# Hidden activations turned by DMA and first rounded on ScalarE, the second bias added on GpSimd, and a changed load order and last tiles, in a one-core block of attention, retention and a quantised feed-forward

### What does this kernel compute?

```python
x = x + xattn(layernorm(x), ctx, ctx, mask)     # 16 heads; 257 keys for each of the 32 sequences
x = x + retention(layernorm(x))                 # causal decay, layernorm of its result, swish gate, Wo
x = x + ffn(layernorm(x))

def bitlinear(x, W, b):                         # both layers of ffn: 512 -> 2048, gelu, 2048 -> 512
    w_scale = clip(mean(abs(W)), EPS, None)
    Wq = clip(round(W / w_scale), -1, 1) * w_scale
    x_scale = clip(max(abs(x), axis=-1), EPS, None)
    xq = clip(round(x * (127 / x_scale)), -128, 127) * (x_scale / 127)
    return xq @ Wq.T + b
```

### What does the change do?

The change has five parts.

*Middle.* For tiles 0 to 5 (`TURNED = T - 2`) the transposes of the rounded activations go from PE to two transposing DMAs per tile, issued by SP (`turn_hidden` in SP's program), which write `hqT` directly; ACT's `keep_hidden` goes with them. `feed_down` waits for the DMAs. SP's loop of stores is written out around them: the store of tile t-1 follows the DMAs of tile t. The first rounding pass moves from DVE to ACT (`round_hidden`, with ROUND as the bias); DVE keeps the second (`limit_hidden`) and runs `measure_tokens(t+1)` ahead of it.

*Second bias.* `b2` is added to the tile of X by POOL (`add_second_bias`, which waits for `y_scaled`, the end of L1212), and `add_forward` becomes one DVE pass where it was two.

*Opening.* SP waits for w_xq's landing before it issues the last two loads of X.

*Last tiles.* In `tail(7)` PE feeds the first half of `feed_down(5)` ahead of `turn_quantised(6)` and turns the retained tile after one quarter of `feed_up(6)`, into bank 1. After it, `turn_hidden(5)` is gone; tiles 6 and 7 still turn on PE. DVE and ACT take the steps of tiles 5, 6 and 7 in another order: ACT's `gated_high(7)` stands ahead of the last Gelu of tile 6, DVE's `add_forward(5)` ahead of `add_retained(7)`, its passes over tile 6 behind `measure_normed(7)`.

*Very end.* Of tile 7's first rounding pass DVE takes one half and ACT the other; of its turned halves ACT copies one and DVE the other.

```diff
+TURNED = T - 2
 ...
+    staged_ready(sp, 0)
 ...
-    with sp.Fori(0, T) as t:
+
+    def turn_hidden(t):
+
+        if later(t):
+            sp.wait_ge(ffn_projected, t)
+        for half in range(2):
+            sp.wait_ge(h_ready, 2 * t + 1 + half)
+            sp.dma_start_transpose(hqT[:, half * FC // 2:(half + 1) * FC // 2, :],
+                                   hq[:, half * FF // 2:(half + 1) * FF // 2]).then_inc(hT_landed[half], 16)
+
+    def store(t):
 ...
+    for t in range(TURNED):
+        turn_hidden(t)
+        if t:
+            store(t - 1)
+    with sp.Fori(TURNED - 1, T) as t:
+        store(t)
 ...
-        if down and more:
-            pe.wait_ge(hT_kept, 2 * (t - 2) + 2)
 ...
-    def turn_retained(t, fed):
+    def turn_retained(t, fed, to=7):
         if later(fed):
-            pe.wait_ge(ffn_biased, fed)
+            pe.wait_ge(out_ready, fed)
 ...
-            last = pe.transpose(bank[7][:, c * P:(c + 1) * P], rT_sb[:, c, :], idf[:, :])
+            last = pe.transpose(bank[to][:, c * P:(c + 1) * P], rT_sb[:, c, :], idf[:, :])
 ...
     def feed_down(t, chunks=range(FC), to=7):
         for f in chunks:
             if f % (FC // 2) == 0:
-                pe.wait_ge(hT_kept, 2 * t + 1 + f // (FC // 2))
+                if isinstance(t, int) and t >= TURNED:
+                    if t == T - 1 and f:
+                        pe.wait_ge(hT_kept_late, 1)
+                    else:
+                        pe.wait_ge(hT_kept, 2 * (t - TURNED) + 1 + f // (FC // 2))
+                else:
+                    pe.wait_ge(hT_landed[f // (FC // 2)], 16 * t + 16)
 ...
-        if down and more:
-            turn_hidden(t - 2)
 ...
-        if down and more:
-            feed_down(t - 2)
+        if down:
+            feed_down(t - 2, range(FC) if more else range(FC // 2))
 ...
-        if back:
-            feed_up(t - 1, (0, 1))
-        turn_retained(t, 0 if not down else t - 1 if more else t - 2)
-        if back:
-            feed_up(t - 1, (2, 3))
+        if more:
+            if back:
+                feed_up(t - 1, (0, 1))
+            turn_retained(t, t - 1 if down else 0)
+            if back:
+                feed_up(t - 1, (2, 3))
+        else:
+            feed_up(t - 1, (0,))
+            turn_retained(t, 0, 1)
+            feed_up(t - 1, (1, 2, 3))
 ...
-    pe.wait_ge(h_biased, 4 * (T - 2) + 2)
-    turn_hidden(T - 3)
-    pe.wait_ge(r_scaled, T)
-    feed_down(T - 3, range(FC // 2))
 ...
-    project_gated(T - 1, 1, False)
+    project_gated(T - 1, 0, False)
 ...
-    feed_down(T - 2, range(FC // 2, 3 * FC // 4), 2)
     pe.wait_ge(h_biased, 4 * (T - 1))
+    pe.wait_ge(hT_kept, 2)
     feed_up(T - 1, range(4))
-    feed_down(T - 2, range(3 * FC // 4, FC), 2)
+    feed_down(T - 2, range(FC // 2, FC), 2)
     turn_hidden(T - 1)
-    pe.wait_ge(ffn_biased, T - 2)
+    pe.wait_ge(out_ready, T - 2)
 ...
+    def round_hidden(t, half, scales=h_quant):
+        act.wait_ge(h_step, 4 * t + 4)
+        part = h_sb[:, half * FF // 2:(half + 1) * FF // 2]
+        act.activation(part, part, ACT.Identity, bias=rounding[:, :], scale=scales[:, 2:3]).then_inc(h_rounded, 1)
+
     def gated_high(t):
 ...
     def keep_hidden(t, half):
-        act.wait_ge(h_turned, 2 * t + half + 1)
+        act.wait_ge(h_turned, 2 * (t - TURNED) + half + 1)
 ...
+        if down:
+            round_hidden(t - 2, 0)
+            round_hidden(t - 2, 1)
 ...
-        if down and more:
-            keep_hidden(t - 2, 0)
-            keep_hidden(t - 2, 1)
 ...
-    keep_hidden(T - 3, 0)
-    keep_hidden(T - 3, 1)
     activate_hidden(T - 2, 2)
+    gated_high(T - 1)
     activate_hidden(T - 2, 3)
-    gated_high(T - 1)
+    round_hidden(T - 2, 0, last_quant)
+    round_hidden(T - 2, 1, last_quant)
 ...
+    round_hidden(T - 1, 1, h_quant)
     keep_hidden(T - 1, 0)
-    keep_hidden(T - 1, 1)
 ...
+    def add_second_bias(t):
+
+        pool.wait_ge(y_scaled, t + 1)
+        at = X[:, bass.ds(t, 1), :].rearrange("p t d -> p (t d)")
+        pool.tensor_tensor(at, at, row_b2[:, :], ALU.add).then_inc(b2_added, 1)
+
     def deviations(t):
 ...
+        add_second_bias(t - 1)
 ...
     with pool.Fori(1, T - 1) as t:
 ...
+    add_second_bias(T - 2)
 ...
+    add_second_bias(T - 1)
 ...
-    def quantise_hidden(t, half, scales=h_quant):
+    def limit_hidden(t, half, rounded=None):
         part = slice(half * FF // 2, (half + 1) * FF // 2)
-        dve.tensor_scalar(h_sb[:, part], h_sb[:, part], scales[:, 2:3], ROUND, ALU.mult, ALU.add).then_inc(h_rounded, 1)
-        dve.wait_ge(h_rounded, 2 * t + half + 1)
+        dve.wait_ge(*(rounded or (h_rounded, 2 * t + half + 1)))
+        if half == 0 and isinstance(t, int) and t == T - 1:
+            dve.wait_ge(h_turned, 2)
+        elif half == 0 and later(t):
+            dve.wait_ge(hT_landed[0], 16 * t)
+            dve.wait_ge(hT_landed[1], 16 * t)
 ...
-    def scale_retained(t):
+    def scale_retained(t, place=7):
 ...
-        moments_of(bank[7][:, :], r_norm, r_stats, r_moments, t + 1, 6)
+        moments_of(bank[place][:, :], r_norm, r_stats, r_moments, t + 1, 6)
         dve.wait_ge(r_moments, t + 1)
-        dve.scalar_tensor_tensor(out=r_sb[:, :], in0=bank[7][:, :], scalar=r_norm[1][:, 0, 0:1],
+        dve.scalar_tensor_tensor(out=r_sb[:, :], in0=bank[place][:, :], scalar=r_norm[1][:, 0, 0:1],
 ...
-    def add_forward(t, part=h_sb[:, 0:D], scales=h_quant, place=7):
+    def add_forward(t, scales=h_quant, place=7):
 ...
-        dve.scalar_tensor_tensor(out=part, in0=bank[place][:, :], scalar=scales[:, 3:4],
-                                 in1=row_b2[:, :], op0=ALU.mult, op1=ALU.add).then_inc(ffn_biased, 1)
-        dve.wait_ge(ffn_biased, t + 1)
-        dve.tensor_tensor(tile(t), tile(t), part, ALU.add).then_inc(out_ready, 1)
+        dve.wait_ge(b2_added, t + 1)
+        dve.scalar_tensor_tensor(out=tile(t), in0=bank[place][:, :], scalar=scales[:, 3:4],
+                                 in1=tile(t), op0=ALU.mult, op1=ALU.add).then_inc(out_ready, 1)
 ...
-        if down:
-            quantise_hidden(t - 2, 0)
-            quantise_hidden(t - 2, 1)
 ...
+        if down:
+            limit_hidden(t - 2, 0)
+            limit_hidden(t - 2, 1)
 ...
+    scale_retained(T - 1, 1)
     bias_hidden(T - 2, 1)
-    scale_retained(T - 1)
 ...
-    measure_part(T - 2, 0, 4)
-    measure_part(T - 2, 1, 4)
     gated_low(T - 1)
-    measure_part(T - 2, 2, 4)
-    measure_part(T - 2, 3, 4)
+    for n in range(4):
+        measure_part(T - 2, n, 4)
     scale_hidden(T - 2, 4, 2 * (T - 2) + 4, last_quant)
-    dve.wait_ge(h_turned, 2 * (T - 2))
-    quantise_hidden(T - 2, 0, last_quant)
-    add_retained(T - 1, 1)
+    add_forward(T - 3)
+    add_retained(T - 1, 0)
     measure_normed(T - 1)
-    quantise_hidden(T - 2, 1, last_quant)
+    limit_hidden(T - 2, 0)
+    limit_hidden(T - 2, 1)
     quantise_tokens(T - 1)
-    add_forward(T - 3, part=r_sb[:, :])
 ...
-    quantise_hidden(T - 1, 0)
-    quantise_hidden(T - 1, 1)
-    add_forward(T - 2, part=r_sb[:, :], scales=last_quant, place=2)
-    add_forward(T - 1, part=r_sb[:, :])
+    first = h_sb[:, 0:FF // 2]
+    dve.tensor_scalar(first, first, h_quant[:, 2:3], ROUND, ALU.mult, ALU.add).then_inc(h_rounded_first, 1)
+    limit_hidden(T - 1, 0, (h_rounded_first, 1))
+    limit_hidden(T - 1, 1, (h_rounded, 2 * (T - 1) + 1))
+    dve.wait_ge(h_turned, 4)
+    dve.tensor_copy(hqT[:, FC // 2:FC, :], bank_b[6][:, :].rearrange("p (c n) -> p c n", n=P)).then_inc(hT_kept_late, 1)
+    add_forward(T - 2, scales=last_quant, place=2)
+    add_forward(T - 1)
```

More of the change, by code:

```diff
@@ L98, in build_block @@
         last_quant = vec("last_quant", [4])
-        h_max = vec("h_max", [4])
+        h_max, rounding = vec("h_max", [4]), vec("rounding", [1])
         lastT = vec("lastT", [C, B])
@@ L204, in build_block @@
         h_step, h_rounded, h_ready = sem("h_step"), sem("h_rounded"), sem("h_ready")
[L205 to L208, removed]
+        h_measured, h_rounded_first, hT_kept_late = sem("h_measured"), sem("h_rounded_first"), sem("hT_kept_late")
+        h_turned, hT_kept, hT_landed = sem("h_turned"), sem("hT_kept"), [sem("hT0_landed"), sem("hT1_landed")]
+        ffn_projected, b2_added, out_ready, stored = (
+            sem("ffn_projected"), sem("b2_added"), sem("out_ready"), sem("stored"))
         block = stack.enter_context(nc.Block())
@@ L865, in _ @@
             pool.memset(eps_retention[:, :], RET_EPS).then_inc(exponents_set, 1)
-            pool.wait_ge(exponents_set, 4)
+            pool.memset(rounding[:, :], ROUND).then_inc(exponents_set, 1)
+            pool.wait_ge(exponents_set, 5)
             def invert_deviation(norm, eps, n, n_moments, moments, veps, rstd, t):
```

### What did one profiled run look like?

How to read it: one execution, slowest core, us unless ns; L and a number is a source line. 1 busy time by engine, 2 the same in 40 slices (tenths; PEclk the granted TensorE clock), 3 DMA queues, 4 the chain that set the end, 5 groups by cost and what they waited for, 6 DMA issues and landing times.

```text
span 757.9 us, 18684 instructions
## 1 busy us (share of the span) xinstructions
PE 718.3 (95%) x7449; PEld 585.3 (77%) x7464; DVE 419.6 (55%) x1100; ACT 325.7 (43%) x699; POOL 187.4 (25%) x151
## 2 busy tenths in 40 slices
PE   4999999999999999999999999998979999999875
PEld 1789888888888898888888888786857877776542
DVE  4832333333655435534532333376378998989785
ACT  3425555463443344443434443653134443453232
POOL 2510000002976565564610000001101101111010
PEclk9999999999999999999999999999889999999998
DMA  7242234332231232221112113541000000000000
GB/s 249 91 171 85 95 114 142 106 106 79 92 112 47 79 109 73 75 87 49 45 31 62 31 31 106 206 169 68 1 1 15 0 14 14 0 14 15 1 14 28
DMA packets 33956, 53.63 MB, mean 71 GB/s; under 512 B 2416, under 2 KB 23152, under 8 KB 32656
## 3 DMA queue, kind: packets, MB, share of 16 engines
q1 hardware_dynamic: 29168, 36.05, 14.7%
q0 software_dynamic: 3328, 16.78, 6.4%
q10 hardware_dynamic: 1440, 0.53, 0.3%
HBM read 51.19 MB, written 2.16 MB: 70 GB/s over the span
## 4 chain that ended last, share of the span: by engine, by line
PE 89%; DVE 5%; DMA 2%; issue 2%; ACT 1%; POOL 0%; SPq 0%; POOLq 0%; DVEq 0%; ACTq 0%
PE bank L228 67%; PE bank L565 4%; PE bank L406 4%; PE bank L581 3%; PE bank L420 3%; PE bank L397 3%; DMA stage<-in_w_xq 2%; PE bank L528 1%; DVE s_sb L1240 1%; PE bank L515 1%; PE bank L574 1%; DMA stage<-in_w_xo 1%; PE bank L502 1%; PE bank L537 1%; DVE h_max L1247 0%
## 5 line engine op out<-in xcount | busy, mean ns | idle before, releaser
L228 PE MATMUL bank<-ctx_high,wk_high 128*128 128x258 f32 x512 | 147.5, 288 | 0.3 <-ACT kT L696 0.2
L228 PE MATMUL bank<-ctx_low,wk_high 128*128 128x258 f32 x512 | 144.6, 282 | 0.0
L228 PE MATMUL bank<-ctx_high,wk_low 128*128 128x258 f32 x512 | 144.1, 281 | 0.0
L228 PEld LDWEIGHTS bank<-ctx_high,wk_high 128*128 128x128 f32 x512 | 96.8, 189 | 13.8 <-issue 13.4
L228 PE MATMUL bank<-wv_high,ctx_high 128*128 128x512 f32 x256 | 105.9, 414 | 0.0
L228 PE MATMUL bank<-wv_low,ctx_high 128*128 128x512 f32 x256 | 101.2, 395 | 0.0
L228 PE MATMUL bank<-wv_high,ctx_low 128*128 128x512 f32 x256 | 100.8, 394 | 0.0
L706 ACT ACTIVATE vals<-bank 128x512 f32<-128x512 f32 x64 | 38.2, 598 | 144.2 <-PE bank L228 144.2
L228 PEld LDWEIGHTS bank<-ctx_low,wk_high 128*128 128x128 f32 x512 | 96.7, 189 | 0.0
L228 PEld LDWEIGHTS bank<-ctx_high,wk_low 128*128 128x128 f32 x512 | 96.4, 188 | 0.0
L696 ACT ACTIVATE kT<-bank,bxk 128x257 f32<-128x257 f32 x128 | 60.2, 472 | 57.0 <-PE bank L228 56.7
(11 more groups left out here) (202 smaller groups left out, 1377.7 us busy)
## 6 DMA issues: line engine op xcount, KB each, us to landing
raw<-in_ctx_t SPq DMA_DIRECT2D x32, 514.0 KB, 4.0
stage<-in_w POOLq DMA_DIRECT2D x16, 1024.0 KB, 5.9
X<-in_x SPq DMA_DIRECT2D x4, 512.0 KB, 9.1
v_last<-last_values SPq DMA_DIRECT2D x32, 64.0 KB
out<-X SPq DMA_DIRECT2D x8, 256.0 KB, 2.0
stage<-in_w_xv SPq DMA_DIRECT2D x1, 1024.0 KB, 8.3
stage<-in_w_xq SPq DMA_DIRECT2D x1, 1024.0 KB, 12.0
stage<-in_w_xk SPq DMA_DIRECT2D x1, 1024.0 KB, 5.6
```

The lines of the kernel that those rows point to most:

```text
L228: last = pe.matmul(to, left(i, c), right(j, c), start=(c == 0 and i + j == 0), stop=(c == C - 1 and i == 1))
```

### How long did it take before?

| | |
|---|---|
| median of 3 runs | 759.66 us |
| the profiled execution: its time, its span | 759.65 us, 757.9 us |
| PE busy | 718.3 us, 95% of the span |
| DVE, ACT, POOL busy | 419.6, 325.7, 187.4 us |
| mean granted clock of PE | 0.984 of full speed |
| chain that ended last, by engine | PE 89%, DVE 5%, DMA 2%, issue 2%, ACT 1% |
| tail, from its first products to the end | about 514 to 758 us |

### What was predicted before the run?

Loop bound by two level paths, PE's work and DVE's chain. 759.65 - 1.2 (opening) + 3.85 (second bias 4.0 less loop's 0.15) - 2.8 (ending) = 759.5 us; own range 758.0 to 761.0, whole range 754.4 to 762.6.

### Did it help?

The edit saved 0.79% of the run time.

The changed kernel takes 753.72 us (median of 8 runs) beside 759.85 us of the kernel before: ratio 0.9921, 95% interval 0.9898 to 0.9944. Run anew it took 754.13 us (9 runs) beside 759.31 us: 0.9948, 0.9931 to 0.9966. So it is faster by 0.5 to 0.8%. The forecast of 759.5 us was wrong: the two medians lie 0.7 and 0.3 us under the whole range of 754.4 to 762.6. The run that was profiled took 751.30 us, the fastest of its eight; that has to be kept in mind when its rows stand beside those of before.

What follows compares the result with a forecast made beforehand.

Steps and rivals of the forecast that it cites:

- What bounds the kernel: Tail loop: PE's work and DVE's chain, from output projection's end to retention's start, are level to 0.1 us.
- the middle: Loop: taking 0.89 us of transposes off PE wins at most 0.1 per iteration, 0.15 us in all.
- The transposing DMAs: Loop, ahead of the second product: two at 2.0 to 4.5 us each stay hidden; at 6.0 each, 2.4 late.
- The second bias: POOL's new addition holds DVE's one-column pass L1200: 0.5 us on each of eight chains, +4.0 us.
- rival 1: POOL's addition holds no one-column pass: 755.5 us, range 754.4 to 756.8, chance 0.32.
- The opening: Start of kernel: w_xq lands 1.5 us earlier, at 12.9; gain 1.2 us, ends 0 and -1.5.
- The ending: From the last tile's retention to the end: -2.8 us, ends -3.4 and -1.0.
- The order: Last tiles' reordered steps: gated tile's parts at R+9.2 instead of R+11.9, feed_up(7) at R+20.35; R: tile 7's retention start.
- The hole at R: PE's idle time ahead of tile 7's retention, filled by half of feed_down(5): full clock expected, retain 1.0 us against 1.94.

Runs made afterwards that it cites:

- bias_alone: Kernel before with only the second bias on POOL and the one-pass add_forward: 758.51 us, ratio 0.9991 to before.
- pool_longer: Changed kernel plus one more POOL pass of 128x512 behind the second bias in each loop pass: 758.79 us, ratio 0.9983 to before.
- before_again: Kernel before, unchanged, run anew: 758.82 us (11 runs).
- after_again: Changed kernel, unchanged, run anew: 754.13 us, ratio 0.9948 to before.
- hole_empty: Changed kernel without the eight products of tile 5's second layer ahead of the last tile's retention: 756.54 us, ratio 0.9967 to before.
- loads_free: Changed kernel without the wait ahead of X's last loads: 754.05 us, ratio 0.9946 to before.
- dma_alone: Kernel before with only the transposing DMAs for tiles 0 to 4 in place of PE's transposes and ScalarE's copies: 757.98 us, ratio 0.9981.

### Why was the prediction wrong, step by step?

**What bounds the kernel, and the middle: right.** Two level paths, at most 0.1 us won per pass: 0.12 measured, with and without the rest of the change, and PE's wait for s_sb in each pass as foretold.

**The transposing DMAs: right.** Hidden, with some 2.4 us to spare; their 3.2 us lie between the two bounds. ScalarE's two rounding passes took 2.38 us together where 1.03 each was reckoned, at no cost.

**The second bias: the step that failed.** "0.5 us on the chain to R", times eight, was +4.0; it is 0. I chose by operation (the same TENSOR_SCALAR as L1212) where the row of another operation, the reciprocal inside 7.10 us of POOL work, had the shape that counts: few columns. after, bias_alone and pool_longer show three times a one-column pass at 0.15 us beside a POOL instruction, and pool_longer a 512-column one held. By the Trainium skill, "SBUF — State Buffer" (Who interferes with whom), tensor_scalar is among the operations that can contend with GpSimd for the shared port pair. By the Trainium skill, "VectorE: DVE Perf Modes" (What auto-detection actually checks), the two-port mode asks for outermost non-unit dimensions that are both even or equal. For 512 columns the traces agree (1.50 against 0.55 us). An operand of one column has no dimension but its partitions that is more than one, so the section doesn't say what it does; the runs do, at 0.15 us. Why it isn't held is not shown. Without this step the sum is 755.5, which was rival 1.

**The opening: mis-sized.** -1.2 was forecast, 0.0 to -0.6 measured. The term took 1.5 us from the landing at 314 GB/s. It left out that the load's own end moves at 111 GB/s and that its landing is seen 0.5 us after the last bytes, and it was worked from a run in which the load was quicker than usual.

**The ending: right in the sum, off in its parts, and so partly luck.** -2.8 forecast (ends -3.4 and -1.0); -3.43 in the first pair of profiles, and 43.23 (before_again) against 40.40 (after_again), -2.8, in the second. The order gave what was forecast: both parts of the gated tile are there at 718.49, R7 + 9.16, forecast R7 + 9.2, and with the clock held up, `feed_up(7)` starts at 724.21 - 703.93 = R7 + 20.28, forecast R7 + 20.35. In after it is at 21.30, since PE's idle 3.14 us ahead of `turn_hidden(6)` cost 1.0 us and not 0.6. The hole at R was worth 1.33 us by hole_empty; the forecast's rows give 0.93, `retain` in 1.01 us instead of 1.94. What made up for it is that the last product ran at a better clock, which the forecast did not count: from `feed_up(7)` to the end after, after_again and loads_free take 18.9 us, before, before_again and dma_alone 20.5 to 20.8, so 1.6 to 1.9 us are gained where 0.8 was forecast. It is steady but for hole_empty, which took 20.5.

**What no step had: chance in the clock.** With 0 (the second bias), -0.6 (the loop, five passes), -0.3 (the opening) and -3.1 (the ending) the sum is 755.6, so rival 1 was the right case, and the two comparisons ask for -4.0 and -6.0 by their ratios. Their intervals meet at 0.9931 to 0.9944, 4.3 to 5.2 us. The range's lower end had room for the steps, and none for slow stretches of up to 7 us that come and go at three places. That they make the rest is not shown. Nor is all of the clock chance: over all runs its mean is 0.984 in before, 0.988 to 0.989 in after and 0.984 to 0.985 in hole_empty, so most of the higher clock seems to go with the filled hole of the last tile, which the ending's figure already holds.

### What carries over to other kernels?

Ask of every DVE pass beside GpSimd work how many columns it has and where its operands lie: here 512-column TENSOR_SCALAR passes from memory to memory waited for the whole GpSimd instruction, one-column passes didn't, and a GpSimd instruction that nobody needs soon is better started behind the last wide pass of the chain (some 5 us here for one line). Taking work off a busy engine is worth no more than the slack to the next path; measure that path's waits first. And the clock behind TensorE's idle places is a cost of its own: before reading a difference of a few us out of two profiles, compare their granted clocks place by place, and fill the idle places ahead of critical products.

### What did the runs show of the hardware that was not expected?

- A 128x1 fp32 TENSOR_SCALAR from memory to memory took 0.15 us in the middle of a 1.27 us POOL addition; a 128x512 one waits until 0.29 us after POOL's end.
- Behind one wait of 1.97 us, the same in ten profiles, the slow stretch came in four and stayed away in six. At another place, with a wait of 2.5 us or more and one of 0.9 to 1.5 us soon after, it came in nine of nine, some 3 or 7 us long. In the three profiles with these waits filled to 0.25 us or less it came at neither place.
- A transposing DMA of 128x1024 bf16 within the chip's memory holds SP 1.31 us (2.62 for two) and lands 3.2 us after issue.
- A load's landing was acted on 0.5 us after its last bytes went through (13.6 and 14.11 us), and the next load's bytes came after 15 us: a wait that chains two loads left the DMA engines empty for over 1 us.
